# Last unit of two attentions: row sums spread by a product with ones, value steps in pieces of 256 queries

## The edit

In both attentions the last unit's division is done in another way: a matrix `spread` with ones, kept only in the row of the sums of each group of 32, is made at the start by GpSimd; at the end TensorE multiplies it with OT for each half of 512 queries, so that every partition of a head gets the head's row sum, and VectorE inverts that and multiplies OT by it. Unit 14 keeps the old way. In the full attention, the last unit's value steps are issued in four pieces of 256 queries, behind the score products 2, 4, 5 and 7 of the eight of a key tile, in place of two parts of 512 behind products 3 and 7. The helper `divide_last` is the same in the banded attention and is shown once.

```diff
@@ -480,6 +480,8 @@
         o_kept, o_done, sums_in, inverted = sem("o_kept"), sem("o_done"), sem("sums_in"), sem("inverted")
         o_half = sem("o_half")
         rsum_out, recip_in, recip_clean = sem("rsum_out"), sem("recip_in"), sem("recip_clean")
+        spread, spread_made, sums_spread = sb("spread", [P, P]), sem("spread_made"), sem("sums_spread")
+        divided = sem("divided")
         block = ctx.enter_context(nc.Block())
 
         ITEMS = G * NT
@@ -543,6 +545,24 @@
             elif r == NT - 1:
                 last.then_inc(o_half, 1)
 
+        QUARTER = T // 4
+        LAST_UNIT_STEPS = {2: 0, 4: 1, 5: 2, 7: 3}
+
+        def last_values(pe, u, r, q):
+
+            if q == 0:
+                pe.wait_ge(prob_ready, STEPS * u + 2 * G * (r + 1) + 2)
+                if r == 0:
+                    pe.wait_ge(o_kept, 2 * u + 2)
+            c = slice(q * QUARTER, (q + 1) * QUARTER)
+            for j in range(G):
+                last = pe.matmul(o[32 * j:32 * j + HD + 1, c], v9[:, u // UPB, u % UPB, r, j, :], prob[r % 2][:, j, c],
+                                 start=r == 0 and q % 2 == 0, stop=r == NT - 1, skip_group_check=True)
+            if q == 3:
+                last.then_inc(prob_free, 1)
+            elif q == 1 and r == NT - 1:
+                last.then_inc(o_half, 1)
+
         AHEAD = (4 if halved else 7)
         FLIP = ITEMS - AHEAD - 1
         EXTRA = lambda item: item >= (8 if halved else 3)
@@ -583,16 +603,18 @@
                         issue(min(2 * due + ((-1, 1), (0, 0))[j % 2][n_piece], limit))
                     elif n_piece == 0:
                         issue(min(2 * due, limit))
+                    if left == 0 and 2 * j + n_piece in LAST_UNIT_STEPS:
+                        last_values(pe, *((u, r - 1) if r else (u - 1, NT - 1)), LAST_UNIT_STEPS[2 * j + n_piece])
                 if item == FLIP:
                     if left:
                         flip_max(pe, (buf + 1) % NBUF, base + ITEMS, 0)
                     if left > 1:
                         pe.wait_ge(qk_in[(buf + 2) % NBUF], QK_LOADS * loaded(i, m + 2))
-                if j % 2 == 1 and r == 0 and m:
+                if left and j % 2 == 1 and r == 0 and m:
                     if j == 1:
                         pe.wait_ge(prob_ready, STEPS * u + 2)
                     values(pe, u - 1, NT - 1, j // 2)
-                if j % 2 == 1 and r >= 1:
+                if left and j % 2 == 1 and r >= 1:
                     if r == 1 and j == 1:
                         pe.wait_ge(o_kept, 2 * u + 2)
                     if j == 1:
@@ -614,8 +636,14 @@
             for u in range(1, NU):
                 pe_unit(pe, (u - 1) // NBUF, (u - 1) % NBUF + 1)
             pe.wait_ge(prob_ready, STEPS * NU + 2)
-            for part in range(2):
-                values(pe, NU - 1, NT - 1, part)
+            for q in range(4):
+                last_values(pe, NU - 1, NT - 1, q)
+            pe.wait_ge(one_free, ONE * NU + 2)
+            pe.wait_ge(spread_made, 3)
+            for n in range(2):
+                pe.wait_ge(o_kept, 2 * NU + 1 + n)
+                c = slice(n * HALF, (n + 1) * HALF)
+                pe.matmul(one[0][:, c], spread[:], M["OT"][:, NU - 1, c], start=True, stop=True).then_inc(sums_spread, 1)
 
         @block.scalar
         def _(act):
@@ -670,6 +698,14 @@
                 dve.wait_ge(sums_in, u * 16 * G + 16 * G)
                 dve.reciprocal(sums[:], sums[:]).then_inc(inverted, 1)
 
+            def divide_last(n, total):
+                c = slice(n * HALF, (n + 1) * HALF)
+                dve.wait_ge(sums_spread, n + 1)
+                dve.reciprocal(M["HT"][:, n, 0:HALF], total).then_inc(divided, 1)
+                dve.wait_ge(divided, 2 * n + 1)
+                dve.tensor_tensor(M["OT"][:, NU - 1, c], M["OT"][:, NU - 1, c], M["HT"][:, n, 0:HALF],
+                                  ALU.mult).then_inc(divided, 1)
+
             def maxima(buf, n0, ended=None):
 
                 for k in range(ITEMS):
@@ -707,19 +743,27 @@
                     unit(u, (m + 1) % NBUF, u - 1)
             for u in range(LOOPS * NBUF + 1, NU - 1):
                 unit(u, (u + 1) % NBUF, u - 1)
-            for u in (NU - 2, NU - 1):
-                invert(u)
+            invert(NU - 2)
+            for n in range(2):
+                divide_last(n, one[0][:, n * HALF:(n + 1) * HALF])
+            dve.wait_ge(divided, 4)
 
         @block.gpsimd
         def _(pool):
             pool.sem_inc(prob_free, 2)
             pool.memset(recip[:], 1.0).then_inc(recip_clean, 1)
-
-            with pool.Fori(0, NU) as u:
+            groups = spread[:].rearrange("p (g c) -> p g c", c=32)
+            pool.memset(spread[:], 1.0).then_inc(spread_made, 1)
+            for n, sign in enumerate((1, -1)):
+                pool.wait_ge(spread_made, n + 1)
+                pool.affine_select(out=groups, in_=groups, compare_op=ALU.is_ge, fill=0.0, base=-HD * sign,
+                                   pattern=[[-32 * sign, P // 32], [0, 32]], channel_multiplier=sign).then_inc(spread_made, 1)
+
+            with pool.Fori(0, NU - 1) as u:
                 pool.wait_ge(recip_in, u * 16 * G + 16 * G)
                 apart(pool, M["passed"])
                 pool.tensor_tensor(M["OT"][:, u, :], M["OT"][:, u, :], recip[:], ALU.mult).then_inc(o_done, 1)
-            pool.wait_ge(o_done, NU + 1)
+            pool.wait_ge(o_done, NU)
 
         @block.sync
         def _(sp):
@@ -764,11 +808,12 @@
                 if u + 1 < NU:
                     send_max(u + 1, (u + 1) % NBUF)
                 spread_inverses(u - 1)
+                if u == NU - 1:
+                    break
                 sp.wait_ge(prob_free, u * NT + NT + 2)
                 fetch_sums(u)
                 if u + NBUF < NU:
                     IN.load(sp, u + NBUF, u % NBUF)
-            spread_inverses(NU - 1)
 
 
 def attend_band(nc, M, name, IN):
@@ -953,6 +1000,12 @@
                 unit(u, u % NBUF, min(2, NU - 1 - u))
             for w in range(4):
                 values_behind(NU, w)
+            pe.wait_ge(spread_made, 3)
+            for n in range(2):
+                pe.wait_ge(one_free[n], freed(NU, n) + 1)
+                pe.wait_ge(o_kept, 2 * NU + 1 + n)
+                pe.matmul(one[n][:], spread[:], M["OT"][:, NU - 1, n * HALF:(n + 1) * HALF],
+                          start=True, stop=True).then_inc(sums_spread, 1)
 
         @block.scalar
         def _(act):
...
@@ -1060,13 +1121,22 @@
             dve.memset(o[:], 0.0).then_inc(clean, 1)
             for v in range(1, NU):
                 unit(v, v % NBUF, v == NU - 1)
-            for u in range(NU - 3, NU):
+            for u in range(NU - 3, NU - 1):
                 invert(u)
+            for n in range(2):
+                divide_last(n, one[n][:])
+            dve.wait_ge(divided, 4)
 
         @block.gpsimd
         def _(pool):
             pool.sem_inc(prob_free, NT)
             pool.memset(recip[:], 1.0).then_inc(recip_clean, 1)
+            groups = spread[:].rearrange("p (g c) -> p g c", c=32)
+            pool.memset(spread[:], 1.0).then_inc(spread_made, 1)
+            for n, sign in enumerate((1, -1)):
+                pool.wait_ge(spread_made, n + 1)
+                pool.affine_select(out=groups, in_=groups, compare_op=ALU.is_ge, fill=0.0, base=-HD * sign,
+                                   pattern=[[-32 * sign, P // 32], [0, 32]], channel_multiplier=sign).then_inc(spread_made, 1)
 
             def select(u, r):
                 a, b = window(r)
@@ -1094,9 +1164,8 @@
                     select(u, r)
                 divide(u - 2)
                 select(u, NT - 1)
-            for u in (NU - 2, NU - 1):
-                divide(u)
-            pool.wait_ge(o_done, NU + 1)
+            divide(NU - 2)
+            pool.wait_ge(o_done, NU)
 
         @block.sync
         def _(sp):
@@ -1153,9 +1222,7 @@
                 unit(u, u % NBUF, u + 2 < NU)
                 if u + 1 < NU:
                     send_max(u + 1, (u + 1) % NBUF)
-            fetch_sums(NU - 1)
-            for u in (NU - 2, NU - 1):
-                spread_inverses(u)
+            spread_inverses(NU - 2)
             sp.wait_ge(M["slots_wiped"], 16 * BLANKS)
 
 
```

## The computation

```
x = L0_attn_x
x = _layernorm(x + _L0_attn_ref(x, ...))   # logits masked to |i-j| <= 128 or token 0
x = _layernorm(x + _L0_ffn_ref(x, ...))
x = _layernorm(x + _L1_attn_ref(x, ...))   # the recurrence
x = _layernorm(x + _L1_ffn_ref(x, ...))    # full attention, then experts
...
logits = einsum('bhqd,bhkd->bhqk', q, k) * SCALE
weights = softmax(logits)                  # exp(l - max) / sum of the row
out = einsum('bhqk,bhkd->bhqd', weights, v)
```

## The kernel as it stood

| what | before |
|---|---|
| time, median of 3 runs | 2133.74 us |
| profiled execution: time, and span in its trace | 2134.61 us, 2132.7 us |
| busy: TensorE, VectorE, ScalarE, GpSimd | 82%, 63%, 55%, 29% |
| 1780 to 1790 us (last unit of the full attention): TensorE, ScalarE busy | 7.69, 7.46 us |
| 1797 to 1812 us: TensorE, ScalarE, VectorE, GpSimd busy | 2.11, 1.19, 0.40, 2.44 us |
| 500 to 518 us: TensorE, ScalarE, VectorE, GpSimd busy | 0.17, 1.29, 0.52, 4.88 us |
| granted clock in these two stretches | 0.65, 0.53 |
| first output projection begins: banded, full attention | 517.83, 1811.94 us |
| a product of 128 x 128 with 128 x 512 float32 elsewhere (line 2034), mean | 659 ns |

### One profiled run, no edit

How to read it: one execution, slowest core, us unless ns; L and a number is a source line. 1 busy time by engine, 2 the same in 40 slices (tenths; PEclk the granted TensorE clock), 3 DMA queues, 4 the chain that set the end, 5 groups by cost and what they waited for, 6 DMA issues and landing times. The chain is left out here.

```text
span 2132.7 us, 32901 instructions
## 1 busy us (share of the span) xinstructions
PE 1741.6 (82%) x10776; PEld 790.8 (37%) x10776; DVE 1354.0 (63%) x3015; ACT 1162.7 (55%) x2094; POOL 618.6 (29%) x707
## 2 busy tenths in 40 slices
PE   6799999996539983637999999999999996669990
PEld 4233333333528981322222222222222221646880
DVE  4888888761462324739887888888887860454554
ACT  4266665562424545452577777777777775332334
POOL 5033444343473553452000000000000001272662
PEclk9699999997668995856799999999999998769995
DMA  4445544423012223006011111111111100211224
GB/s 127 120 91 112 106 104 105 102 51 89 32 49 67 70 61 79 1 0 186 1 24 28 30 27 35 38 31 27 27 27 28 30 4 7 83 51 37 86 79 126
DMA packets 135330, 126.61 MB, mean 59 GB/s; under 512 B 28193, under 2 KB 117841, under 8 KB 130577
## 3 DMA queue, kind: packets, MB, share of 16 engines
q1 hardware_dynamic: 126096, 106.02, 20.8%
q0 software_dynamic: 9088, 18.70, 2.6%
HBM read 71.71 MB, written 50.84 MB: 57 GB/s over the span
## 5 line engine op out<-in xcount | busy, mean ns | idle before, releaser
L678 DVE TENSOR_REDUCE att_negmax<-att_one 128x1 f32<-128x1024 f32 x512 | 603.1, 1219 | 128.3 <-PE att_one L505 128.1
L505 PE MATMUL att_st<-in_q,in_k 96*128 96x512 bf16 x1024 | 393.8, 388 | 12.8 <-ACT att_prob L633 4.9
L505 PE MATMUL att_one<-in_k,in_q 96*128 96x512 bf16 x1024 | 362.5, 400 | 22.9 <-DVE att_negmax L678 14.1
L633 ACT ACTIVATE HT<-att_st 128x512 f32<-128x512 f32 x512 | 279.6, 597 | 152.3 <-PE att_st L505 152.3
L633 ACT ACTIVATE att_prob<-att_st 128x512 f32<-128x512 f32 x512 | 277.9, 596 | 94.6 <-PE att_st L505 94.6
L721 POOL TENSOR_TENSOR OT<-OT,att_recip 128x1024 f32 x16 | 37.6, 2352 | 792.4 <-DMA att_recip<-rsum 792.4
L505 PEld LDWEIGHTS att_st<-in_q,in_k 96*128 96x128 bf16 x1024 | 97.8, 97 | 430.5 <-ACT att_prob L633 189.0
L1024 DVE CUSTOM_DVE_ANT_0 att_junk<-att_one,band 128x387 bf16<-128x387 f32 (+1 forms) x448 | 227.0, 539 | 39.3 <-PE att_one L841 37.0
L977 ACT ACTIVATE att_prob<-att_st 128x774 f32<-128x774 f32 (+1 forms) x224 | 175.0, 787 | 123.4 <-PE att_st L866 122.5
L1664 POOL DMA_INDIRECT sent<-moe_ys,dis_target x156 | 156.5, 1003 | 156.8 <-ACT moe_ys L1784 128.9
L841 PE MATMUL att_one<-in_k,in_q 96*128 96x387 bf16 (+1 forms) x448 | 154.0, 346 | 20.6 <-DVE att_tops L1024 17.9
(11 more groups left out here) (316 smaller groups left out, 2277.0 us busy)
## 6 DMA issues: line engine op xcount, KB each, us to landing
slots<-blank SPq DMA_DIRECT2D x64, 258.0 KB, 5.0
moe_xs<-slots SPq DMA_DIRECT2D x78, 129.0 KB, 2.2
in_q<-parts SPq DMA_DIRECT2D x48, 193.5 KB
in_k<-parts SPq DMA_DIRECT2D x48, 193.5 KB
in_q<-parts SPq DMA_DIRECT2D x48, 192.0 KB
in_k<-parts SPq DMA_DIRECT2D x48, 192.0 KB
OT<-sent SPq DMA_DIRECT2D x16, 512.0 KB, 7.3
parts<-OT SPq DMA_DIRECT2D x24, 258.0 KB, 4.8
```

Of the source, the lines that this page charges most:

```text
L505: last = pe.matmul(dst[:, c:c + n], left[:, j, r * P:(r + 1) * P], right[:, j, t0:t0 + n], start=True, stop=not masks, skip_group_check=True)
L633: act.activation(prob[r % 2][:, j, c0:c0 + n], st[:, step % 2, 0:n], ACT.Exp, scale=SCALE).then_inc(prob_ready, 1)
L678: dve.tensor_reduce(negmax[buf][:, k:k + 1], one[k % 2][:, 0:width(r)], AX.X, ALU.max, negate=True).then_inc(one_free, 1)
```

## On the chip

Faster: a run takes 0.52% less time than it did.

| what | before | after |
|---|---|---|
| time, median | 2133.74 us (2129.75 to 2140.22, nine runs) | 2123.12 us (2119.85 to 2129.14, nine runs) |
| ratio to before, 95% interval | | 0.9948 (0.9932 to 0.9963), about 11 us less |
| profiled execution: time, span | 2134.61, 2132.7 us | 2120.74, 2118.7 us |
| last keep to first projection: banded attention | 16.66 us | 10.20 us |
| last keep to first projection: full attention | 12.22 us | 9.06 us |

A forecast was written before the change was run, and what follows sets the result against it. The prediction took unhidden chains at both attentions' ends, and ScalarE's stalls in the full attention's last unit, as the cost. Savings of 8.1 + 3.7 + 1.7 = 13.5 us take 2133.7 to about 2120 us, range 2112 to 2126.

The forecast's parts named there:

- The block's end is exposed.: Ends of both attentions: the output projection starts only when the block ends, with GpSimd's last multiply; nothing hides this chain.
- The reciprocal is the dear term, 3.1 us for 512 elements.: Both new ends: VectorE's reciprocal grows 5.7 ns an element, to 3.1 us for 512, against 0.69 for a multiply.
- 8.0 us from keep to the end of the division, so 8.1 and 3.7 us saved.: Both ends: two halves cost 7.6 us, begun about 0.3 us after both keeps; saves 8.1 us banded, 3.7 full.
- Each quarter piece stalls ScalarE 0.31 us, four a tile, 1.7 us in all.: Last unit of the full attention: four pieces of 256 stall 1.25 us a tile for 1.46, saving about 1.7 us.
- All of it passes to the end.: Whole kernel: the full 13.5 us saved reaches the end, as the projection starts the next chain at once.
- The way to the other side: Full attention's last unit: quarter pieces stall like halves, costing 12 us, kernel 2134 us; within 0.3% 0.06, slower 0.03.

## Review

### Why the prediction was right, and where a step missed

**The main cause.** The kernel gained 11 us (ratio 0.9948, 0.9932 to 0.9963) because the chain from the last unit's kept output to the output projection got shorter in both attentions, from 16.7 to 10.2 us and from 12.2 to 9.1 us, and because the last unit of the full attention lost 4.5 us of ScalarE's waits. These sum to 14.1 us. The two traces are 14.0 us apart, but not item for item: 1.3 us went back in the projection behind the full attention, and the stages outside differ by as much either way. The forecast of 13.5 us came near partly by luck: it had the two ends 2.1 us too large (11.8 for 9.7) and the last unit 2.8 us too small (1.7 for 4.5). In both ends a chain of transfers, a small reciprocal and a 2.3 us multiply on GpSimd gave way to two products on TensorE and four instructions on VectorE; in the banded attention unit 14's write, read and multiply came off the path as well.

**"The block's end is exposed."** Right. The projection began 0.5 us after VectorE's last multiply in the banded attention (510.29, 510.83) as it had begun 0.5 us after GpSimd's.

**"The reciprocal is the dear term, 3.1 us for 512 elements."** Right, slightly small. It was extrapolated from 253 ns at 16 elements and 344 ns at 32, and measured 3.36 us. With the reciprocals replaced by copies of 0.69 us, which leaves the division out, the full attention's stretch fell from 9.06 to 3.72 us and the kernel to 2111.31 us: the new ends are bound by the reciprocals. The Trainium skill, VectorE: DVE Perf Modes, section "First, the fixed hardware budget", says that Reciprocal runs as an iterated divide with a repeat count of 8; the traces agree that it is a long instruction, 3.36 us against 0.69 for a copy of the same shape, but this ratio is 4.9, and no run shows the count.

**"8.0 us from keep to the end of the division, so 8.1 and 3.7 us saved."** Somewhat large. The stretch measured 9.66 us in the banded attention and 8.51 in the full one, and the savings were 6.5 and 3.2. The two reciprocals account for 0.5 us in each. The rest is what comes before them. The prediction had VectorE begin 0.3 us after the last keep, which is ScalarE's copy of the last half of the output to OT; it began 0.4 us after it in the full attention and 1.6 us in the banded one. The product was priced at 0.66 us, but that is the mean of one record, and a product has two: from a product's start to the reciprocal's start passed 1.16 us in the full attention. In the banded one it was 1.93 us, 0.8 more, because the granted clock was 0.61 from 500 to 502 us and 0.54 from 502 to 504, most of the time at the lower level of 1.2 GHz, and each record took 1.04 to 1.06 us for 0.59 to 0.69. And there ScalarE's two copies of the output to OT end 0.5 us apart and not 0.9, so that less of the first half's product is over when the second ends.

**"Each quarter piece stalls ScalarE 0.31 us, four a tile, 1.7 us in all."** This is the step that failed. Each wait was priced nearly right, 0.27 us, but their number was wrong: two of the four pieces caused none. The tile took 5.06 us where the prediction had 5.58, and the unit ended 4.5 us earlier. I had charged every piece as if TensorE came to it without a lead. What the timelines show is every second piece without a wait. Putting the pieces behind score products 1, 3, 5 and 7, so that none follow each other directly, left two waits and 4.93 us. My explanation that closeness of the pieces makes one free was refuted by that run, and in the whole change's timeline the piece that follows closest on another is one that stalls. The better account, argued and not tested by itself, is that a wait of ScalarE gives TensorE a lead of one product, which the next piece uses up; the timeline fits it, as TensorE issued two score products in a row behind each stalling piece and one or two with a pause between behind the others.

**"All of it passes to the end."** Not quite shown, and partly wrong. Behind the full attention's end the first 128 records of the projection took 17.35 us in place of 16.07. TensorE had done nothing for 7.8 us; the granted clock was 1.00 until 1794, 0.51 after it, and 0.50 until past 1804. In the kernel before, it was low for a longer part of the idle time but back sooner after the projection's start, at 0.72 already in the window from 1814 to 1816, with the start at 1811.94. With 30 unused products in the gap the clock stayed at 1.00 and the same records took 14.53 us. So in these traces the idle stretch cost the projection 1.5 us before and 2.8 us after, and 1.3 us of the end's 3.2 went back there. The loss against the filled gap is shown; that the new end loses more than the old one is less sure. In three other kernels with the new end the records took 16.47, 16.92 and 17.08 us, and in a second one with the old end 16.58. The Trainium skill, TensorE: Matmul & The Clock Gate, section "What's actually happening", says that a gate passes half or all of the 2.4 GHz pulses by how busy the array has recently been; the busy gap that kept 1.00 agrees.

**What stays open.** The parts, each run alone, give less than their stretches: the ends alone took 9.5 us off their stretches and 5.3 us off the time (3.2 to 7.5), the pieces alone 4.5 and 2.1 (5.1 less to 0.6 more). The whole change and the ends alone differ by the pieces only, and their ratios, 0.9948 and 0.9975, by 5.8 us with intervals that do not overlap, so beside the new ends the pieces do show in the time. With the new ends alone 4 us are missing by the times and 6.9 us by the one trace, and there they lie outside the ends: it was 2.5 us later than before at the banded attention's last keep, took 2.8 us more between the two ends and 1.6 us more behind the second. Why is not settled. The first of these is no larger than scatter: the traces place that keep anywhere from 500.4 to 504.9 us, and the latest is of the kernel with the pieces alone, whose code up to there is that of the kernel before, which had it at 501.2. One trace for each kernel cannot tell such scatter from a cost in the other two. With only the banded end put back the kernel took 2130.03 us, ratio 0.9962 (0.9945 to 0.9980), which allows the full 6.4 us of that end and also nearly none; but between the two ends the traces with the old and the new banded end differ by 2.8 us at most, so the 6.4 us are not given back there as a whole.

**The way to the other side** that the prediction named, each quarter piece stalling as long as a half did, did not happen: 0.27 us against 0.70 to 0.76.

### What to carry to other kernels

Where a block ends in a chain that nothing hides, price each of its links: here transfers gave way to compute and the gain was real, but two thirds to three quarters of the new chain are reciprocals whose time grows with every element of the free dimension, 3.36 us for 512 where 32 took 0.34. Inverting the sums before they are spread would keep the reciprocal small. This wasn't tried.

When a long TensorE step sits between products that feed another engine, do not multiply one stall by the number of pieces: here every second piece came without one. Look at the period over a whole round, 5.79 to 5.06 us here.

For changes of half a per cent, compare stretches in the traces beside the times; several parts here were plain in their stretches and invisible in the median.

### What the runs showed of the hardware

- In the kernel with copies in place of the reciprocals, VectorE's multiply of two operands in SBUF took 1.59 us when it began beside GpSimd's multiply and 0.69 alone, and ended 0.54 us after GpSimd; in the whole change a reciprocal that read PSUM took 3.36 us beside GpSimd and 3.35 alone, and a copy that read PSUM 0.69 and 0.68. The Trainium skill, SBUF — State Buffer, section "SBUF: two separate sides", says that the pair of ports that both engines share is locked for a whole instruction and the loser waits, and counts an instruction of VectorE with two SBUF inputs among those that take it; these rows agree.
- Less idle time before a TensorE stretch did not make it faster. After gaps of 12.9 and 12.8 us in TensorE's rows the projection's 128 records took 16.07 and 16.58 us, after one of 7.8 us 17.35, 17.08, 16.92 and 16.47 us in four kernels, and after one of 2.5 us, with the reciprocals left out, 16.09. Only a gap filled with work, 1.1 us of idle time, gave 14.53.
